# A message-passing kernel: the inputs of two MLPs go into the products whole, in f32, instead of in three bf16 parts

## The chip, the core and the metric

The kernel runs on one core of a Trainium2 chip, as one program with one launch. The metric is the device time of one execution in microseconds: the median of the runs, 749.6 us for the kernel before (three runs, 747.36 to 750.6).

## The reference

A graph has 3125 nodes of 32 features (8 scalars, 8 vectors of 3) and 53125 edges, sorted by destination. For every edge the features of its two ends are joined, weighted by the output of one small MLP on the ten edge attributes, combined with the edge's direction, passed through a second layer weighted by a second MLP on the same ten attributes, gated, and summed over the edges of each destination. A layernorm of the node's features plus that sum is the output. What concerns this case is the first layer of both MLPs:

```python
def _mlp(emb, w1, w2):                      # emb: (E, 10)
    h = jax.nn.relu(emb @ w1 / jnp.sqrt(jnp.float32(w1.shape[0])))
    return h @ w2 / jnp.sqrt(jnp.float32(w2.shape[0]))
...
w = _mlp(emb, fc1_w1, fc1_w2)               # (E, 512), first layer of weights
s_t = a1 * (einsum('eu,euw->ew', s1, Wss) + einsum('eu,euw->ew', vdot1, Wvv))
v_t = a1 * (einsum('eu,euw->ew', s1, Wsv)[:, :, None] * sh1[:, None, :]
            + einsum('euk,euw->ewk', v1, Wvs))
w2 = _mlp(emb, fc2_w1, fc2_w2)              # (E, 384), second layer of weights
...
x = layernorm(x + segment_sum(edge_out * norm[:, None], edge_dst))
```

## The kernel before

The edges are padded to 104 blocks of 512 (four tiles of 128). The program writes the order of each engine out by hand: a loop over steps `i` from -5 to 104, in which each engine does its part of several blocks at once. Engines wait for each other through semaphores only.

For block `m` the features at the sources are gathered by GpSimd (four indirect DMAs), those at the destinations come from a window of 42 node rows by a matmul with a one-hot matrix (`rows`, `spread_places`, `spread_edges`). GpSimd multiplies in the direction (`directions`), VectorE sums (`sum_along`), TensorE turns the features (`turn_features`, L966), ScalarE copies them (`copy_f`). TensorE's `first_layer(m)` (L1058) writes banks 0 to 3 of PSUM, VectorE's `products(m)` (`p`, L751) multiplies these with the hidden layer h1, and TensorE sums them with `sum_1(m)` (L978) into bank 7. ScalarE copies that as bf16 three times (`part_of_v`, L528), and two matmuls (`less_part`, L985) take the rounded parts off in between, so that the three copies hold the value in three bf16 parts. `repeat(m)` (L1014) spreads them over banks 0 to 3 again, `products2(m)` (`z`, L789) multiplies with h2, `sum_2(m)` (L996) sums, `copy_u`, `turn` (L1038) and VectorE's `gates`, `gate_sums`, `gated`, `outputs` finish the edge, and `over_nodes` (L1006) and `accumulate` add to the nodes. Since `p` and `z` share banks 0 to 3, `repeat` of a block waits for the next block's `p`, and `first_layer` of the block after that waits for this `z`.

The hidden layers h1 and h2 come from `hidden_1(m)` (L1045) into bank 5 and `hidden_2(m)` (L1051) into bank 6. Each is one bf16 matmul over 90 rows (in three strips at partitions 0, 32 and 64): the inputs are split into three bf16 parts that add up to the f32 value, and so are the weights (`w_first`). ScalarE applies the relu to each (L534, L540).

The split is made 12 blocks at a time: SP loads 120 rows of f32 inputs (`load_super`), ScalarE rounds them, GpSimd subtracts, ScalarE rounds the rest, GpSimd subtracts again (`part_of_emb` L550, `rest_of_emb` L394 and L397), and SP stores the three parts into the scratch tensor `e_dram` (`store_super`). For each block `load_emb` then loads the three parts three times, one for each strip, into one of three buffers `emb`. The first stretch is split in the fill, before the loop; block 0's load is issued by ScalarE's own queue (L583, L588).

In the fill VectorE further makes constants (selection matrices, scaled weights, normalised edge directions), the nodes are stored in three bf16 parts in scratch, from where the windows are loaded, and the one-hot places are stored and loaded. Some constants are made while the loop runs: `late_constants` at step 0, and the directions of the edges behind block 15 in eight steps at steps -2, -2, 0, 0, 0, 1, 1, 1 (L651 to L665).

Of the kernel before, what the change touches and what calls it, by code (L numbers as in the profile page):

```python
# [13 lines left out]
N = 3125  # L14
# [23 lines left out]
FIRST = 8  # L38
STRIPES = ((0, 112), (112, P))
# [8 lines left out]
def program(nc, xp, xt, src_t, dst_t, dst_rows, base_col, bases_row, emb, vec_t, wgt, w1, w2a, w2b, out):  # L48
    ctx = ExitStack()
    with ctx:  # L50
# [27 lines left out]
        w_first = sb("w_first", [96, 2, 128], BF16)  # L78
# [15 lines left out]
        e_dram = nc.dram_tensor("e_dram", (PARTS, NB * HID, BE), BF16, kind="Internal").ap()  # L94
# [52 lines left out]
        w1_s = early(96, 2 * 128).rearrange("p (n c) -> p n c", n=2)  # L147
        w1_mid = early(96, 128).bitcast(BF16).rearrange("p (n c) -> p n c", n=2)
# [37 lines left out]
        weights_loaded = sem("weights_loaded")  # L186
# [26 lines left out]
        e_loaded = sem("e_loaded")  # L213
        e_part_ready = sem("e_part_ready")
        e_rest_ready = sem("e_rest_ready")
        e_stored = sem("e_stored")
        emb_zeroed = sem("emb_zeroed")
# [55 lines left out]
        def _(sp):  # L273
            def load_window(m):
                if m >= 3:
                    sp.wait_ge(rows_done, m - 2)
                base = sp.value_load(bases[0:1, m:m + 1], min_val=0, max_val=N - 1)
# [17 lines left out]
            def load_super(q):  # L295
                rows = min(SB, NB - SB * q) * HID
                if q >= 1:
                    sp.wait_ge(e_part_ready, PARTS * q)
                sp.dma_start(e_in[0:rows], emb[SB * HID * q:SB * HID * q + rows, :]).then_inc(e_loaded, 16)

            def store_super(q):
                rows = min(SB, NB - SB * q) * HID
# [41 lines left out]
            for i in STEPS:  # L344
# [4 lines left out]
                if i >= 1 and i % SB == 1 and i // SB + 1 < SUPERS:  # L349
                    load_super(i // SB + 1)  # L350
# [284 lines left out]
        def _(dve):  # L635
# [178 lines left out]
            for i in STEPS:  # L814
# [16 lines left out]
                if real(i + 2):  # L831
                    sum_along(i + 2)
# [364 lines left out]
```

## Time and profile before

| | |
|---|---|
| median of three runs | 749.6 us (747.36 to 750.6) |
| the profiled execution | 750.19 us, span of the trace 748.4 us |
| VectorE busy | 691.4 us, 92% |
| TensorE busy (matmuls) | 660.6 us, 88% |
| ScalarE busy | 560.6 us, 75% |
| GpSimd busy | 528.0 us, 71% |
| mean granted TensorE clock | 0.965 of full speed |

The span is that of one execution under the profiler, from the first to the last instruction. Busy time is the union of an engine's instructions; a busy TensorE need not be at its peak. A group's idle time is the time the engine stood just before its instructions, with the instruction that ended most of it. The granted clock is a share of the full 2.4 GHz; 0.5 is 1.2 GHz.

### The profile page before, as it was taken

What the parts mean: (1) busy time and instruction counts of PE and PEld (TensorE: products, weight loads), DVE (VectorE), ACT (ScalarE), POOL (GpSimd) and SP (SyncE); (2) the same over time, 40 slices, a digit from 0 to 9 for tenths busy, and PEclk for the clock granted to TensorE, in tenths of its full rate; (3) what the DMA queues carried; (4) which work ended last, traced back from release to release, by engine and by line L of the source; (5) the groups of instructions that cost most, each with busy time, mean ns of one, the idle gap of its engine ahead of it and who ended that gap; (6) DMA issues with size and microseconds to landing.
All of it is one profiled execution on the core that took longest, in us unless ns stands there. A gap on an engine that the chain in (4) does not pass through costs nothing.

```text
span 748.4 us, 19251 instructions
## 1 busy us (share of the span) xinstructions
PE 660.6 (88%) x5905; PEld 287.2 (38%) x6006; DVE 691.4 (92%) x1231; ACT 560.6 (75%) x1281; POOL 528.0 (71%) x653
## 2 busy tenths in 40 slices
PE   3369999999999999999999999999999999999974
PEld 2113344444444444444443344344433443444322
DVE  7488999999999999999999999999999999999974
ACT  3248888787888887888888878888888788888741
POOL 5686888778876887688768876887678877887100
PEclk7569999999999999999999999999999999999997
DMA  5411211221111112121112111212121111111000
GB/s 131 111 34 46 47 32 29 42 42 28 29 43 40 37 29 42 24 47 29 42 28 48 30 43 23 48 29 44 27 48 29 30 34 39 27 28 28 12 1 23
DMA packets 45821, 28.49 MB, mean 38 GB/s; under 512 B 23298, under 2 KB 43940, under 8 KB 45720
## 3 DMA queue, kind: packets, MB, share of 16 engines
q1 hardware_dynamic: 31402, 19.43, 10.1%
q0 software_dynamic: 13312, 6.84, 6.7%
q8 instruction: 52, 0.85, 0.5%
q10 hardware_dynamic: 1006, 0.96, 0.5%
q14 instruction: 49, 0.40, 0.2%
HBM read 22.46 MB, written 4.74 MB: 36 GB/s over the span
## 4 chain that ended last, share of the span: by engine, by line
DVE 49%; PE 37%; issue 5%; DVEq 2%; ACT 1%; POOL 1%; ACTq 0%
DVE p_s L751 23%; DVE z_s L789 19%; PE ps L1058 16%; PE ps L978 5%; PE ps L996 4%; PE ps L1038 2%; DVE m L805 2%; DVEq L757 2%; DVE m L800 2%; PE ps L966 2%; PE ps L985 1%; PE ps L1014 1%; PE ps L1051 1%; PE ps L1006 1%; PE ps L1045 1%
## 5 line engine op out<-in xcount | busy, mean ns | idle before, releaser
L374 POOL DMA_INDIRECT xs<-in_xp,src_i x416 | 401.1, 964 | 115.3 <-issue 103.9
L751 DVE TENSOR_TENSOR p_s<-ps,h 128x2048 f32<-128x2048 f32 x104 | 238.3, 2292 | 22.6 <-PE ps L1058 22.0
L789 DVE TENSOR_TENSOR z_s<-ps,h 128x2048 f32<-128x2048 f32 x104 | 237.4, 2282 | 1.2 <-PE ps L1014 1.2
L528 ACT CAST v_s<-ps 128x512 bf16<-128x512 f32 x312 | 182.1, 584 | 49.4 <-PE ps L978 44.3
L1058 PE MATMUL ps<-f,w_f 32*128 32x512 f32 x832 | 120.4, 646 | 36.9 <-DVE z_s L789 29.5
L996 PE MATMUL ps<-z_s,w_z 128*32 128x512 f32 x832 | 111.5, 608 | 3.0 <-DVE z_s L789 2.5
L978 PE MATMUL ps<-p_s,sum_m 128*32 128x512 f32 x832 | 112.5, 610 | 0.6 <-DVE p_s L751 0.5
L494 ACT COPY f<-ps 128x512 f32<-128x512 f32 x104 | 61.0, 587 | 41.4 <-PE ps L966 41.4
L416 POOL TENSOR_TENSOR along<-fe,r 128x192 f32<-128x192 f32 x104 | 54.1, 521 | 33.0 <-ACT fe L506 26.6
L1038 PEld LDWEIGHTS ps<-ident,u 128*128 128x128 f32 x416 | 44.0, 141 | 87.1 <-issue 87.0
L534 ACT ACTIVATE h<-ps 128x512 f32<-128x512 f32 x104 | 62.2, 598 | 19.4 <-PE ps L1045 12.0
L540 ACT ACTIVATE h<-ps 128x512 f32<-128x512 f32 x104 | 62.2, 598 | 13.5 <-PE ps L1051 8.3
L488 ACT ACTIVATE oht<-ps 126x512 bf16<-126x512 f32 x104 | 62.4, 600 | 11.7 <-POOL e_part L397 5.3
L500 ACT COPY u<-ps 128x512 f32<-128x512 f32 x104 | 61.1, 588 | 13.1 <-PE ps L996 2.5
L1038 PE MATMUL ps<-ident,u 128*128 128x128 f32 x416 | 68.5, 287 | 0.0
L966 PE MATMUL ps<-ident,fe 128*128 128x128 f32 x416 | 63.5, 276 | 4.6 <-ACT ohs L523 4.5
L985 PEld LDWEIGHTS ps<-v_s,less 128*128 128x128 bf16 x208 | 19.9, 96 | 90.0 <-ACT v_s L528 72.2
L417 POOL TENSOR_TENSOR fe<-fe,r 128x192 f32<-128x192 f32 x104 | 54.0, 519 | 0.0
L966 PEld LDWEIGHTS ps<-ident,fe 128*128 128x128 f32 x416 | 49.2, 143 | 7.4 <-issue 6.2
L1006 PEld LDWEIGHTS ps<-ohs,eo_all 128*32 128x32 f32 x832 | 25.3, 108 | 69.1 <-issue 66.7
L1058 PEld LDWEIGHTS ps<-f,w_f 32*128 32x128 f32 x832 | 35.5, 186 | 34.4 <-issue 34.4
L1014 PE MATMUL ps<-v_s,rep_m 32*128 32x512 bf16 x416 | 41.2, 387 | 6.7 <-DVE p_s L751 6.6
(129 smaller groups left out, 855.8 us busy)
## 6 DMA issues: line engine op xcount, KB each, us to landing
emb<-e_dram SPq DMA_DIRECT2D x309, 30.0 KB
xs<-in_xp,src_i POOLq DMA_INDIRECT x416
e_dram<-e_part SPq DMA_DIRECT2D x7, 360.0 KB
e_in<-in_emb SPq DMA_DIRECT2D x8, 240.0 KB
window<-x_dram SPq DMA_DIRECT2D x104, 7.9 KB
eo_all<-in_vec_t SPq DMA_DIRECT2D x1, 528.0 KB, 5.0
x_dram<-eo_all SPq DMA_DIRECT2D x1, 525.0 KB
place<-place_dram SPq DMA_DIRECT2D x26, 20.0 KB
```

Source lines behind the costliest of these rows:

```text
L374: nc.gpsimd.indirect_dma_start(xs_r[n][:, t, :], None, xp, bass.IndirectOffsetOnAxis(src_i[:, m * T + t:m * T + t + 1], axis=0)).then_inc( ...
L488: nc.scalar.activation(oht_r[m % 2][:], oht_ps, ACT.Relu).then_inc(oht_copied, 1)
L528: nc.scalar.copy(v_s[:], v_ps).then_inc(v_step, 1)
L534: nc.scalar.activation(h1_r[m % 2][:], h1_ps, ACT.Relu, scale=1.0 / math.sqrt(10.0)).then_inc(h1_ready, 1)
L540: nc.scalar.activation(h2_r[m % 3][:], h2_ps, ACT.Relu, scale=1.0 / math.sqrt(10.0)).then_inc(h2_ready, 1)
L751: nc.vector.tensor_tensor(p_s[:], ps[:, 0:4, :], h1_r[m % 2][:].unsqueeze(1).to_broadcast([128, 4, BE]), ALU.mult).then_inc(p_done, 1)
L789: nc.vector.tensor_tensor(z_s[:], ps[:, 0:4, :], h2_r[k % 3][:].unsqueeze(1).to_broadcast([128, 4, BE]), ALU.mult).then_inc(z_done, 1)
L966: last = nc.tensor.transpose(f_ps[:, TE * t:TE * t + TE], fe_r[m % 2][:, t].rearrange("p g c -> p (g c)"), ident[:])
L978: last = nc.tensor.matmul(v_ps[32 * g:32 * g + 32], sum_m[:].rearrange("p n c -> p (n c)"), p_s[:, g, :], start=True, stop=True)
L996: last = nc.tensor.matmul(s2_ps[32 * g:32 * g + 32], w_z[:, min(g, 1), :], z_s[:, g, :], start=True, stop=True)
L1038: last = nc.tensor.transpose(ps[:, bank, TE * t:TE * t + TE], u_r[k % 2][:, TE * t:TE * t + TE], ident[:])
L1058: last = nc.tensor.matmul(ps[:, g, :], w_f[32 * g:32 * g + 32], f_r[m % 2][32 * g:32 * g + 32], start=True, stop=True)
```

## The change

The inputs are no longer split. `load_emb` loads the ten f32 rows of a block twice, at partitions 0 and 32, straight from the input tensor. The weights are the ten f32 rows of each MLP at the same partitions (`w_whole`). `hidden_1` is an f32 product of the rows at 0, `hidden_2` of those at 32, so the two stand on two row groups of TensorE, and `hidden_1(i+1)` moves from behind `rows` to right behind `hidden_2(i)`. Gone are the scratch tensor, its loads and stores, the splits on ScalarE and GpSimd, the zeroing of `emb`, and the split of the weights on VectorE.

The fill is reordered with it: SP reads the first three window bases into registers ahead; ScalarE and VectorE put the second part of x before that of the places; GpSimd gathers blocks 0 and 1 in one go and later blocks in other steps; VectorE's `repeat_constants` move to step -2, `second_weights` to step 0, `late_constants` to step 2, and the steps of the late directions to 0, 1, 3, 3, 3, 4, 4, 4.

```diff
+WHOLE = 3
-        emb_r = [sb(f"emb{n}", [96, BE], BF16) for n in range(3)]
-        e_in = sb("e_in", [SB * HID, BE])
-        e_rest = sb("e_rest", [SB * HID, BE])
-        e_part = sb("e_part", [SB * HID, PARTS, BE], BF16)
+        emb_r = [sb(f"emb{n}", [32 + HID, BE]) for n in range(WHOLE)]
+        w_whole = sb("w_whole", [32 + HID, 128])
...
             def load_emb(m):
-                sp.wait_ge(e_stored, 16 * (m // SB + 1))
-                if m >= 3:
-                    sp.wait_ge(h2_done, m - 2)
-                for first in (0, 32, 64):
-                    sp.dma_start(emb_r[m % 3][first:first + PARTS * HID], e_dram[:, m * HID:m * HID + HID, :]
-                                 ).then_inc(emb_loaded[m % 3], 16)
+                if m >= WHOLE:
+                    sp.wait_ge(h2_done, m - WHOLE + 1)
+                for first in (0, 32):
+                    sp.dma_start(emb_r[m % WHOLE][first:first + HID], emb[m * HID:m * HID + HID, :]
+                                 ).then_inc(emb_loaded[m % WHOLE], 16)
...
-            gather(0, 0, 3)
-            rest_of_emb(0, 0)
-            gather(0, 3, T)
+            gather(0, 0, T)
+            gather(1, 0, T)
...
-            act.wait_ge(e_part_ready, PARTS)
-            act.dma_start(e_dram[:, 0:SB * HID, :].rearrange("n r e -> r n e"), e_part[0:SB * HID]).then_inc(e_stored, 16)
             copy_oht(0)
-            act.wait_ge(emb_zeroed, 1)
-            act.wait_ge(e_stored, 16)
-            for first in (0, 32, 64):
-                act.dma_start(emb_r[0][first:first + PARTS * HID], e_dram[:, 0:HID, :]).then_inc(emb_loaded[0], 16)
...
+                if i == -2:
+                    repeat_constants()
                 if i == 0:
+                    second_weights()
+                if i == 2:
                     late_constants()
...
-                for step, at_step in enumerate((-2, -2, 0, 0, 0, 1, 1, 1)):
+                for step, at_step in enumerate((0, 1, 3, 3, 3, 4, 4, 4)):
...
             def hidden_1(m):
...
-                nc.tensor.matmul(h1_ps, w_first[:, 0, :], emb_r[m % 3][:], start=True, stop=True).then_inc(h1_done, 1)
+                nc.tensor.matmul(h1_ps, w_whole[0:HID], emb_r[m % WHOLE][0:HID], start=True, stop=True).then_inc(h1_done, 1)
...
             def hidden_2(m):
...
-                nc.tensor.matmul(h2_ps, w_first[:, 1, :], emb_r[m % 3][:], start=True, stop=True).then_inc(h2_done, 1)
+                nc.tensor.matmul(h2_ps, w_whole[32:32 + HID], emb_r[m % WHOLE][32:32 + HID], start=True, stop=True).then_inc(h2_done, 1)
...
                 if real(i):
                     hidden_2(i)
+                if real(i + 1):
+                    hidden_1(i + 1)
                 if real(i):
                     sum_1(i)
...
-                if real(i + 1):
-                    hidden_1(i + 1)
                 if real(i):
                     less_part(i, 0)
```

TensorE in a steady block, before, from `repeat` to the first layer (`ps` is PSUM, the names behind the arrow are what is read):

```order
L1014 MATMUL ps<-v_s,rep_m 128x512 x4
L1051 MATMUL ps<-emb,w_first 128x512
L978 MATMUL ps<-p_s,sum_m 32x512 x4
L1006 MATMUL ps<-ohs,eo_all 32x42 x4
L956 MATMUL ps<-spread,place 128x42 x4
L1026 MATMUL ps<-window,oht 128x32 x4
L1045 MATMUL ps<-emb,w_first 128x512
L985 MATMUL ps<-v_s,less 128x512
L1058 MATMUL ps<-f,w_f 128x512 x4
```

And now, where both hidden layers read `w_whole` (here L973 is hidden_2, L967 hidden_1, L899 sum_1, L906 less_part, L980 the first layer):

```order
L934 MATMUL ps<-v_s,rep_m 128x512 x4
L973 MATMUL ps<-emb,w_whole 128x512
L967 MATMUL ps<-emb,w_whole 128x512
L899 MATMUL ps<-p_s,sum_m 32x512 x4
L926 MATMUL ps<-ohs,eo_all 32x42 x4
L877 MATMUL ps<-spread,place 128x42 x4
L946 MATMUL ps<-window,oht 128x32 x4
L906 MATMUL ps<-v_s,less 128x512
L980 MATMUL ps<-f,w_f 128x512 x4
```

hidden_1 has moved from ahead of less_part to ahead of sum_1; nothing else in the block has moved.

VectorE from the second `sum_along` after the first `p` to the second `p`, before (L739 to L746 are `late_constants`, L656 to L660 directions, `h_0` and `h_1` tell the blocks apart):

```order
L783 TENSOR_REDUCE fe<-along 128x4x16
L739 TENSOR_SCALAR w_z<-w_z 128x64
L740 TENSOR_SCALAR w_z<-w_z 128x8
L741 CAST iota<-iota_i 128x125
L743 CAST dst_f<-dst_i 128x416
L744 MEMSET acc 128x3200
L745 TENSOR_REDUCE strip_sum<-ident 128x32
L746 TENSOR_SCALAR centre<-strip_sum 128x32
L656 RECIPROCAL eo_all<-eo_all 128x352
L658 TENSOR_TENSOR eo_all<-eo_all 128x352
L660 TENSOR_TENSOR eo_all<-eo_all 128x352
L751 TENSOR_TENSOR p_s<-ps,h_1 128x2048
```

And now, from the same place over the second `p` to the third (L668 is `p`, L706 `z`, L653 and L654 `second_weights`, L574 and L576 the first two steps of the directions):

```order
L700 TENSOR_REDUCE fe<-along 128x4x16
L653 TENSOR_SCALAR w_z<-w_z 128x64
L654 TENSOR_SCALAR w_z<-w_z 128x8
L574 TENSOR_TENSOR r<-eo_all 128x352x3
L668 TENSOR_TENSOR p_s<-ps,h_1 128x2048
L706 TENSOR_TENSOR z_s<-ps,h_0 128x2048
L700 TENSOR_REDUCE fe<-along 128x4x16
L576 TENSOR_REDUCE eo_all<-r 128x352
L668 TENSOR_TENSOR p_s<-ps,h_0 128x2048
L706 TENSOR_TENSOR z_s<-ps,h_1 128x2048
```

The eight instructions of the constants and directions that stood between the first two `p` now stand behind the third and later ones; two scalings of weights and one product have taken their place.

ScalarE in the fill, before, from the last part of x (L563) to the rows of block 0 (L513), with its DMAs of the split (L583, L588):

```order
L563 CAST eo_all<-eo_all 125x25x32
L550 CAST e_part<-e_rest 120x512
L581 ACTIVATE eo_all<-eo_all 128x64
L583 DMA e_dram<-e_part 120x3x512
L488 ACTIVATE oht<-ps 126x512
L588 DMA emb<-e_dram 30x1x512 x3
L523 ACTIVATE ohs<-ps 128x168
L506 COPY fe<-xs 128x16x8
L513 COPY fe<-ps 128x16x8
```

And now (L495 is the last part of x, L436 the one-hot's copy, L461 the rows of block 0):

```order
L495 CAST eo_all<-eo_all 125x25x32
L511 ACTIVATE eo_all<-eo_all 128x64
L436 ACTIVATE oht<-ps 126x512
L471 ACTIVATE ohs<-ps 128x168
L454 COPY fe<-xs 128x16x8
L461 COPY fe<-ps 128x16x8
```

The second rounding of the split, the store and the three loads are gone, and nothing has come in between.

## Rows read from the trace of the kernel before

**Rows 1.** The page's totals: busy us (share of the span) and instructions of each engine.

```profile
PE 660.6 (88%) x5905; PEld 287.2 (38%) x6006; DVE 691.4 (92%) x1231; ACT 560.6 (75%) x1281; POOL 528.0 (71%) x653
```

**Rows 2.** The page's groups: line, form, count | busy us, mean ns | idle before, releaser.

```profile
L751 DVE TENSOR_TENSOR p_s<-ps,h 128x2048 f32<-128x2048 f32 x104 | 238.3, 2292 | 22.6 <-PE ps L1058 22.0
...
L1058 PE MATMUL ps<-f,w_f 32*128 32x512 f32 x832 | 120.4, 646 | 36.9 <-DVE z_s L789 29.5
...
L978 PE MATMUL ps<-p_s,sum_m 128*32 128x512 f32 x832 | 112.5, 610 | 0.6 <-DVE p_s L751 0.5
```

**Rows 3.** Timeline of one steady block: start us, duration us, engine, line [idle before].

```profile
298.99 2.29 DVE L751 TENSOR_TENSOR p_s<-ps,h 128x2048 f32<-128x2048 f32 x1 [0.19 <-PE ps L1058]
...
301.38 0.39 PE L1014 MATMUL ps<-v_s,rep_m 32*128 32x512 bf16 x4
...
301.70 0.39 PE L1051 MATMUL ps<-emb,w_first 96*128 96x512 bf16 x1
301.86 2.28 DVE L789 TENSOR_TENSOR z_s<-ps,h 128x2048 f32<-128x2048 f32 x1
...
302.08 1.07 PE L978 MATMUL ps<-p_s,sum_m 128*32 128x512 f32 x8
...
303.20 0.59 ACT L528 CAST v_s<-ps 128x512 bf16<-128x512 f32 x1 [0.48 <-PE ps L978]
...
303.49 0.38 PE L1045 MATMUL ps<-emb,w_first 96*128 96x512 bf16 x1
303.84 0.10 PEld L985 LDWEIGHTS ps<-v_s,less 128*128 128x128 bf16 x1 [0.28 <-ACT v_s L528]
...
304.28 1.14 PE L1058 MATMUL ps<-f,w_f 32*128 32x512 f32 x8 [0.42 <-DVE z_s L789]
...
305.22 0.38 PE L940 MATMUL ps<-place,spread 5*126 5x512 bf16 x1
...
305.48 2.29 DVE L751 TENSOR_TENSOR p_s<-ps,h 128x2048 f32<-128x2048 f32 x1 [0.20 <-PE ps L1058]
...
305.52 0.39 PE L985 MATMUL ps<-v_s,less 128*128 128x512 bf16 x1
...
305.85 1.06 PE L996 MATMUL ps<-z_s,w_z 128*32 128x512 f32 x8
```

**Rows 4.** Line L751's summary: duration ns min/median/max, first and last start us.

```profile
L751 DVE TENSOR_TENSOR p_s<-ps,h x104: 2278/2292/2293, 38.0 to 715.3; 128x2048 f32<-128x2048 f32 x104
```

**Rows 5.** Timeline of VectorE: the eighth `p`.

```profile
90.93 2.29 DVE L751 TENSOR_TENSOR p_s<-ps,h 128x2048 f32<-128x2048 f32 x1 [0.20 <-PE ps L1058]
```

**Rows 6.** Timeline of the fill, ScalarE, TensorE and the DMA queues.

```profile
18.69 3.58 SPq L278 DMA_DIRECT2D window<-x_dram  x3
...
22.95 2.39 ACTq L588 DMA_DIRECT2D emb<-e_dram  x3
...
25.39 0.31 ACT L523 ACTIVATE ohs<-ps 128x168 f32<-128x168 f32 x1 [4.89 <-issue]
...
26.07 0.29 PE L1026 MATMUL ps<-window,oht 126*128 126x32 bf16 x4
...
32.27 0.30 ACT L506 COPY fe<-xs 128x128 f32<-128x128 f32 x1 [4.67 <-DMA xs<-in_xp,src_i]
...
37.97 2.29 DVE L751 TENSOR_TENSOR p_s<-ps,h 128x2048 f32<-128x2048 f32 x1 [0.47 <-PE ps L1058]
```

**Rows 7.** DMA issues by line: KB each, median us from issue to landing.

```profile
w_z<-in_w2b SPq DMA_DIRECT2D x1, 32.0 KB, 2.2
```

**Rows 8.** Busy time by stretch: us, busy (count) of each engine, granted clock, DMA share, GB/s.

```profile
30.00:40.00 10.00, 5.94 (x27) 2.69 (x27) 4.91 (x4) 4.59 (x13) 8.27 (x11) 0.50 0.29 73
```

**Rows 9.** Groups by line and form, VectorE's late constants and directions: busy us, mean ns.

```profile
L744 DVE MEMSET acc<- 128x3200 f32 x1 | 2.7, 2725 | 0.6 <-issue 0.6
...
L656 DVE RECIPROCAL eo_all<-eo_all 128x352 f32<-128x352 f32 x1 | 2.3, 2345 | 0.0
...
L665 DVE TENSOR_TENSOR r<-eo_all 128x1056 f32<-128x1056 f32 x1 | 1.3, 1259 | 0.0
```

More of the change, by code:

```diff
@@ L276, in load_window @@
                     sp.wait_ge(rows_done, m - 2)
-                base = sp.value_load(bases[0:1, m:m + 1], min_val=0, max_val=N - 1)
+                    base = sp.value_load(bases[0:1, m:m + 1], min_val=0, max_val=N - 1)
+                else:
+                    base = first_bases[m]
                 sp.dma_start(window_r[m % 3][:], x_dram[bass.ds(base, WIN), :, :].rearrange("m n c -> (m n) c")
@@ L348, in _ @@
                     load_window(i + 5)
[L349 to L353 removed]
+                if real(i + 3) and i + 3 >= WHOLE:
                     load_emb(i + 3)
@@ L670, in _ @@
             setup[0] += 1
-            for n in range(3):
-                last = nc.vector.memset(emb_r[n][:], 0.0)
-            last.then_inc(emb_zeroed, 1)
             dve.wait_ge(pool_consts, 5)
@@ L729, in _ @@
-            link(nc.vector.tensor_tensor(of_part[:, 1:2], of_part[:, 1:2], of_part[:, 2:3], ALU.add))
-            link(nc.vector.tensor_tensor(of_part[:, 0:1], of_part[:, 0:1], of_part[:, 2:3], ALU.add))
-            nc.vector.tensor_scalar(less[0][:], ident[:], of_part[:, 1:2], -1.0, ALU.mult, ALU.mult).then_inc(rep_step, 1)
-            for g in range(4):
-                link(nc.vector.tensor_scalar(sel_g[:, g, :], sel_w[:], of_group[:, g:g + 1], of_part[:, 0:1], ALU.mult, ALU.mult))
-                nc.vector.tensor_copy(rep_m[:, g], sel_g[:, g, :].unsqueeze(1).to_broadcast([128, 16, 8])).then_inc(rep_step, 1)
@@ L736, in late_constants, with repeat_constants @@
-            def late_constants():
-                dve.wait_ge(weights_loaded, 48)
+            def repeat_constants():
+                link(nc.vector.tensor_reduce(of_group[:], ident[:].rearrange("p (g c) -> p g c", g=4), AX.X, ALU.add))
+                link(nc.vector.tensor_reduce(of_part[:], ident[:].rearrange("p (g n c) -> p n g c", g=4, n=4), AX.XY, ALU.add))
+                nc.vector.tensor_scalar(less[1][:], ident[:], of_part[:, 2:3], -1.0, ALU.mult, ALU.mult).then_inc(rep_step, 1)
+                link(nc.vector.tensor_tensor(of_part[:, 0:1], of_part[:, 0:1], of_part[:, 1:2], ALU.add))
+                link(nc.vector.tensor_tensor(of_part[:, 1:2], of_part[:, 1:2], of_part[:, 2:3], ALU.add))
+                link(nc.vector.tensor_tensor(of_part[:, 0:1], of_part[:, 0:1], of_part[:, 2:3], ALU.add))
+                nc.vector.tensor_scalar(less[0][:], ident[:], of_part[:, 1:2], -1.0, ALU.mult, ALU.mult).then_inc(rep_step, 1)
+                for g in range(4):
+                    link(nc.vector.tensor_scalar(sel_g[:, g, :], sel_w[:], of_group[:, g:g + 1], of_part[:, 0:1], ALU.mult, ALU.mult))
+                    nc.vector.tensor_copy(rep_m[:, g], sel_g[:, g, :].unsqueeze(1).to_broadcast([128, 16, 8])).then_inc(rep_step, 1)
```

132 lines of the change are left out of this document (33 added, 99 removed).

## The prediction

> **What bounds the kernel now.** I read the page's totals first, then the groups by line, then one steady block, then the fill. The totals show two engines near their limit, VectorE 92% and TensorE 88% busy [rows 1]; a share is an average, so the question is which wait ends last inside a block. The groups show that VectorE's products `p` (L751, 2.29 us) wait for the first layer (L1058, 22.0 us in all, 0.2 a block), and that the first layer waits for VectorE's products `z` (29.5 of 36.9 us) [rows 2].
>
> The steady block shows that ring [rows 3]. `p` runs from 298.99 to 301.28, `repeat` (L1014) follows at 301.38, `z` runs from 301.86 to 304.14, the first layer starts at 304.28 and takes 1.14, and the next `p` starts at 305.48: a period of 6.49. Beside `z` runs a second strand, and the reader is to see how little room it has: hidden_2 (L1051) at 301.70, sum_1 (L978) 302.08 to 303.15, ScalarE's copy of `v` (L528) 303.20 to 303.79, the weights of the first less_part (L985) at 303.84, and only then the first layer in TensorE's order. The matmul of that less_part has no record here; with the 0.39 of the one at 305.52 it ends at 304.23, 0.05 before the first layer starts. The one at 305.52 ends at 305.91 and lets its successor L996 start at 305.85, 0.06 ahead of that. So the strand has 0.05 to 0.11 to spare; I take 0.10. Whatever delays sum_1 by more lengthens every block.
>
> **The change, part by part.** *The hidden layers.* hidden_2 and hidden_1 were one bf16 matmul each, 0.39 and 0.38. hidden_1 stood at 303.49 (L1045), where TensorE waits for the copy of `v` anyway, so its going from there frees nothing. Both now stand between `repeat` and sum_1, as f32 products of 10 rows on two row groups. The trace has no such pair; the nearest rows are its other f32 products. L1058 is four products on four row groups and takes 1.14 from start to end [rows 3]; its 832 records in 104 blocks are eight per block, two passes of each product, 646 ns each [rows 2]. L978 is the same on four column groups, 1.07, 610 ns a pass. If two row groups take as long as four, the pair takes 1.07 to 1.14. It can start at 301.70, as L1051 did, or earlier, as it has the 32-row shape of `repeat`: L940, which has the row shape of the L1058 ahead of it, starts at 305.22, 0.20 before L1058's end at 305.42; for the pair that would be 301.57. sum_1 has another shape and starts near the end of what is ahead of it (at 302.08 behind L1051's end at 302.09; L996 0.06 early behind L985). Low bound: 301.57 + 1.07 - 0.06 = 302.58, which delays sum_1 by 0.50; high bound: 301.70 + 1.14 = 302.84, by 0.76. A bound below nothing is the second rival's matter. I take 0.57, near the low end, as only two products' weights have to be loaded. Less the spare 0.10 that is **+0.47 us a block** (0.39 to 0.71). What stands behind sum_1 in TensorE's queue (over_nodes, spread_edges, rows, less_part) moves back with it, and the copy of `v`, for which ScalarE already idled, waits longer, so nothing hides the delay: it goes through the first layer to `p`, and VectorE's wait before `p` grows from 0.20 to about 0.67.
>
> A rule of the Trainium skill (TensorEngine Tiling (Array Packing), Key Properties) is that TensorE empties when the tiling mode changes, not when the tile does. The starts of L940 and L978 above agree with it. By it the pair starts at 301.57, without it at 301.70, and the block would be 0.13 longer.
>
> *The loads.* SP issued three DMAs of emb a block, three blocks ahead, from the scratch tensor; now it issues two straight from the input. They wait for the same hidden_2 as before and have some two blocks (13 us) of cover. Cost nothing; if one came late, hidden_1 would stand at the head of TensorE's queue ahead of sum_1 and the block would wait with it.
>
> *The split.* Every twelfth block GpSimd and ScalarE split a new stretch of inputs. From the eighth `p` at 90.93 to the last at 715.3 [rows 4, 5] there are 96 periods in 624.4 us, 6.504 on average; what they have over 6.49 is 1.4 us in all, and I let it go: -1.4.
>
> *The fill.* Before, ScalarE idled 4.89 us until 25.39, because its queue waited for the stored parts and then issued three DMAs (22.95, 2.39 long), so that the first block's rows (L1026) came only at 26.07; it idled another 4.67 until 32.27 for the gather of block 1, and the first `p` came at 37.97 [rows 6]. After, no such DMAs stand in ScalarE's queue, eight gathers go out in one go, and the window sets the first rows. The scratch copy of x is still stored behind the first places, so the window loads stay at about 18.7; with 2.2 us to land, as w_z's load had [rows 7], the rows come at about 21, 5 earlier. From there to the first `p` it was 11.9; without the 4.67, but with hidden_1 as an f32 product at the lower level of the clock (granted 0.5, 1.2 GHz, in that stretch [rows 8]: an estimated 2 x 1.07 in place of about 0.6), it is some 8.8: the first `p` at about 29.8, 8 earlier.
>
> This lead is then spent. VectorE's work on constants and directions is mostly not dropped but moved, from blocks -2 to 1 to blocks -2 to 4: late_constants to block 2 (its memset takes 2.73 after 0.6 of issue; some 4.4 with the small ones), the reciprocal (2.35) and two smaller steps to block 3 (some 4.1), the last three (1.26 the longest) to block 4 (some 2.1) [rows 9]. A block of VectorE is 6.49 - 0.20 = 6.3 in full; blocks 2 and 3 lack about 0.7 of it for what has not begun, so blocks 2 to 4 take some 10.0, 9.9 and 8.6, bound by VectorE. The two blocks ahead of them run in part at the lower level, and the gather of block 2 is now issued only behind block 1's directions: 10.5 and 8.5. Two blocks of 6.96 follow. The eighth `p` then comes at 29.8 + 19.0 + 28.5 + 13.9 = 91.2, against 90.93, so I take 0. If the clock rises sooner it is -4, if the first stretch is slower +5.
>
> **The sum**, on the profiled execution (750.19 us around a span of 748.4): 96 x 0.47 = 45.1, less 1.4, plus 0, makes 793.9. That run lies 0.6 above the median of 749.6, so 793 us. The work behind the last `p` is untouched.
>
> **The rivals.** *Passes in the program's order.* If TensorE starts no pass before the one ahead of it has started, hidden_1's first pass waits for hidden_2's second, and the pair takes three waves instead of two, 0.5 more (L1058's second wave starts 1.14 - 0.65 = 0.5 after its first). The block would be 0.97 longer, 96 x 0.97 = 93, the fill some 2 more: about 842 us. Against it: the eight passes of L1058 fit into 1.14, so those of four products go side by side, although the program lists product after product. For it: between these two products stands a wait for a semaphore, and inside L1058 none does.
>
> The Trainium skill (TensorE: Matmul & The Clock Gate, The mechanism) has matmuls strictly in order of start and end, which is this rival. L1058's 1.14 speaks against it here.
>
> *The delay is swallowed.* If the first layer stays bound by `z`, because the pair takes little more than one pass, the period stays 6.49, the 1.4 goes, and two blocks of 6.49 put the eighth `p` at 90.3: about 747 us, up to 4 less with a better fill. That is the side on which it is not slower; it decides where the pair takes under about 0.65 from its start to its end. For it: the first layer's wait is mostly put down to `z`. Against it: that names who came last, and here by 0.1; one f32 pass of 512 columns alone takes 0.61 (L978), and a product has two.
>
> **How the numbers follow.** Forecast 0.85, passes in order 0.06, swallowed 0.07, something else 0.02 (slower). The forecast's own range: 749.6 + 37.4 (0.39 a block) - 1.4 - 4 = 782 to 749.6 + 68.2 (0.71) - 1.4 + 5 = 821. With 3 on either side for the spread of the runs (747.36 to 750.6) the range is 779 to 824; the rivals lie outside. A difference under 0.5% (3.7 us) can't be told from none here. Swallowed splits into 0.04 no change and 0.03 faster, so slower is 0.93.
>
> **What would show it.** Right: `p` to `p` at 6.9 to 7.0 in the steady stretch; VectorE's wait before `p` at 0.6 to 0.7 a block, still ended by the first layer; the first layer's own wait ended by less_part or the copy of `v`, no longer by `z`; the pair 1.07 to 1.14 long; the first `p` near 30 and the eighth near 91. Wrong: a period of 6.5 (swallowed) or of 7.4 and more (in order), or an eighth `p` outside 87 to 96.

## The result: 5.4% slower, and the profile after

The kernel after takes 790.1 us (median of eight runs, 788.21 to 791.38), the kernel before 749.6 (eight runs beside them, 747.36 to 750.6): a ratio of 1.054, 95% interval 1.0525 to 1.0561. The profiled execution of after took 788.23 us around a span of 786.4, so that the spans differ by 38.0 us.

Where the 38.0 lie is read from the products `p`, one per block. Line L668's summary in after (duration ns min/median/max, first and last start) answers to [rows 4]:

```profile
L668 DVE TENSOR_TENSOR p_s<-ps,h x104: 2277/2292/2293, 28.3 to 753.1; 128x2048 f32<-128x2048 f32 x104
```

And the row of the eighth `p` in after's timeline of VectorE (start, duration, idle before) answers to [rows 5]:

```profile
92.21 2.29 DVE L668 TENSOR_TENSOR p_s<-ps,h 128x2048 f32<-128x2048 f32 x1 [0.59 <-PE ps L980]
```

From the eighth `p` to the last are 96 periods. They took 715.3 - 90.93 = 624.4 before and take 753.1 - 92.21 = 660.9 now: 36.5 more, or 0.38 a block. The eighth `p` comes 1.3 later, and what follows the last takes 0.2 more (33.3 to the end of the span, 33.1 before). Nearly all of the loss is in the steady blocks.

The page of after shows what bounds these. Its totals and its chain of waits by engine, then its groups (line, form, count, then busy us and mean ns, then idle before and releaser):

```profile
PE 692.7 (88%) x6112; PEld 298.5 (38%) x6214; DVE 686.4 (87%) x1223; ACT 554.8 (71%) x1263; POOL 505.0 (64%) x635
...
PE 78%; DVE 8%; issue 6%; ACT 4%; POOL 0%; DVEq 0%; DMA 0%; ACTq 0%
...
L668 DVE TENSOR_TENSOR p_s<-ps,h 128x2048 f32<-128x2048 f32 x104 | 238.3, 2291 | 65.5 <-PE ps L980 65.5
...
L980 PE MATMUL ps<-f,w_f 32*128 32x512 f32 x832 | 121.5, 654 | 51.6 <-ACT v_s L476 24.2
...
L967 PE MATMUL ps<-emb,w_whole 10*128 10x512 f32 x208 | 109.1, 603 | 0.0
L973 PE MATMUL ps<-emb,w_whole 10*128 10x512 f32 x208 | 107.9, 597 | 0.0
```

The same chain by engine on the page of before:

```profile
DVE 49%; PE 37%; issue 5%; DVEq 2%; ACT 1%; POOL 1%; ACTq 0%
```

The two groups of the hidden layers hold 208 records each for 104 blocks, two recorded passes for each product. VectorE's idle time ahead of `p`, nearly all of it a wait for the first layer, was 22.6 us in all and is 65.5 [rows 2]; VectorE's share fell from 92% to 87% and TensorE's stayed at 88% [rows 1], but the chain of waits, which ran through VectorE for 49% of the span and through TensorE for 37%, now runs through TensorE for 78%. So TensorE's own order of work now sets the end. What the first layer (L980) waits for is told best by the line's own summary (us, times):

```profile
  ACT v_s L476: 24.2, 46
  DVE acc L681: 22.9, 47
  DVE z_s L706: 4.1, 8
```

Before, `z` ended 29.5 of 36.9 us of that wait [rows 2]; now it ends 4.1, in eight blocks, and the copy of `v` has its place. The half put down to `acc` (L681) has to be read with care: the first layer has no wait on `acc` in the code. In the block below L681 ends at 304.11, and ScalarE's copy of `v`, which the less_part just ahead of the first layer needs, at 304.02; the summary names what came last by the profile.

One steady block of after, in the timeline (start, duration, engine, line, idle before); it answers to [rows 3]:

```profile
298.72 2.29 DVE L668 TENSOR_TENSOR p_s<-ps,h 128x2048 f32<-128x2048 f32 x1 [0.58 <-PE ps L980]
...
301.12 0.40 PE L934 MATMUL ps<-v_s,rep_m 32*128 32x512 bf16 x4
...
301.35 0.59 PE L967 MATMUL ps<-emb,w_whole 10*128 10x512 f32 x1
301.35 0.59 PE L973 MATMUL ps<-emb,w_whole 10*128 10x512 f32 x1
...
301.78 0.58 PE L967 MATMUL ps<-emb,w_whole 10*128 10x512 f32 x1
301.78 0.58 PE L973 MATMUL ps<-emb,w_whole 10*128 10x512 f32 x1
302.30 1.07 PE L899 MATMUL ps<-p_s,sum_m 128*32 128x512 f32 x8
...
303.43 0.59 ACT L476 CAST v_s<-ps 128x512 bf16<-128x512 f32 x1 [0.43 <-PE ps L899]
...
303.92 0.19 DVE L681 TENSOR_TENSOR acc<-acc,ps 128x42 f32 x1
...
304.39 1.14 PE L980 MATMUL ps<-f,w_f 32*128 32x512 f32 x8 [0.45 <-DVE acc L681]
...
305.60 2.29 DVE L668 TENSOR_TENSOR p_s<-ps,h 128x2048 f32<-128x2048 f32 x1 [0.59 <-PE ps L980]
```

The reader is to see three distances. From `repeat` to sum_1 it is 1.18 (301.12 to 302.30), where it was 0.70 (301.38 to 302.08): sum_1 comes 0.48 later in the block. The pair between them takes 1.01 to 1.02 (the rows are rounded) from 301.35 to the end of its second passes at 302.36, with both products side by side and the second passes 0.43 behind the first. From sum_1 to the next `p` it is 3.30, where it was 3.40: the strand behind sum_1 has lost its 0.10 of spare. So 0.48 - 0.10 = 0.38, and the period is 6.88 in place of 6.49; the 0.01 between the two differences lies ahead of `repeat`, which follows `p` by 2.40 now and by 2.39 before.

### The profile page after: what moved, and what is told of

Same layout as the page of the kernel before. It is cut to its first block, busy times and chain, and to the rows that moved or that the text cites. A ratio compares the mean times of both kernels' runs of the same rounds, so it can differ in the third digit from the quotient of the medians.

```text
span 786.4 us, 19390 instructions
## 1 busy us (share of the span) xinstructions
PE 692.7 (88%) x6112; PEld 298.5 (38%) x6214; DVE 686.4 (87%) x1223; ACT 554.8 (71%) x1263; POOL 505.0 (64%) x635
## 4 chain that ended last, share of the span: by engine, by line
PE 78%; DVE 8%; issue 6%; ACT 4%; POOL 0%; DVEq 0%; DMA 0%; ACTq 0%
PE ps L980 15%; PE ps L899 13%; PE ps L916 12%; PE ps L967 10%; PE ps L958 7%; PE ps L887 5%; PE ps L934 4%; PE ps L906 4%; ACT v_s L476 4%; DVE p_s L668 3%; PE ps L861 2%; PE ps L926 2%; DVE eo_all L688 1%; DVE z_s L706 1%; DVE acc L681 1%
## 5 line engine op out<-in xcount | busy, mean ns | idle before, releaser
L668 DVE TENSOR_TENSOR p_s<-ps,h 128x2048 f32<-128x2048 f32 x104 | 238.3, 2291 | 65.5 <-PE ps L980 65.5
L706 DVE TENSOR_TENSOR z_s<-ps,h 128x2048 f32<-128x2048 f32 x104 | 237.5, 2283 | 1.1 <-PE ps L934 1.0
L980 PE MATMUL ps<-f,w_f 32*128 32x512 f32 x832 | 121.5, 654 | 51.6 <-ACT v_s L476 24.2
L488 ACT ACTIVATE h<-ps 128x512 f32<-128x512 f32 x104 | 62.1, 597 | 73.6 <-PE ps L973 73.6
L899 PE MATMUL ps<-p_s,sum_m 128*32 128x512 f32 x832 | 112.5, 613 | 0.0
L967 PE MATMUL ps<-emb,w_whole 10*128 10x512 f32 x208 | 109.1, 603 | 0.0
L973 PE MATMUL ps<-emb,w_whole 10*128 10x512 f32 x208 | 107.9, 597 | 0.0
L436 ACT ACTIVATE oht<-ps 126x512 bf16<-126x512 f32 x104 | 62.1, 597 | 15.1 <-PE ps L861 4.7
L887 PE MATMUL ps<-ident,fe 128*128 128x128 f32 x416 | 63.9, 277 | 2.1 <-ACT ohs L471 2.1
L906 PEld LDWEIGHTS ps<-v_s,less 128*128 128x128 bf16 x208 | 19.8, 95 | 94.5 <-ACT v_s L476 89.3
```

Of the source, the lines that this page charges most:

```text
L668: nc.vector.tensor_tensor(p_s[:], ps[:, 0:4, :], h1_r[m % 2][:].unsqueeze(1).to_broadcast([128, 4, BE]), ALU.mult).then_inc(p_done, 1)
L706: nc.vector.tensor_tensor(z_s[:], ps[:, 0:4, :], h2_r[k % 3][:].unsqueeze(1).to_broadcast([128, 4, BE]), ALU.mult).then_inc(z_done, 1)
L887: last = nc.tensor.transpose(f_ps[:, TE * t:TE * t + TE], fe_r[m % 2][:, t].rearrange("p g c -> p (g c)"), ident[:])
L899: last = nc.tensor.matmul(v_ps[32 * g:32 * g + 32], sum_m[:].rearrange("p n c -> p (n c)"), p_s[:, g, :], start=True, stop=True)
L967: nc.tensor.matmul(h1_ps, w_whole[0:HID], emb_r[m % WHOLE][0:HID], start=True, stop=True).then_inc(h1_done, 1)
L973: nc.tensor.matmul(h2_ps, w_whole[32:32 + HID], emb_r[m % WHOLE][32:32 + HID], start=True, stop=True).then_inc(h2_done, 1)
```

## The experiments

### One recorded pass instead of two

Both hidden products read the upper halves of the f32 words, as bf16, which is one pass each. The lower 16 bits of inputs and weights are left out; instructions, loads and order stay.

```diff
+            def upper(t, first):
+                return t[first:first + HID].bitcast(BF16).rearrange("p (c n) -> p c n", n=2)[:, :, 1]
...
-                nc.tensor.matmul(h1_ps, w_whole[0:HID], emb_r[m % WHOLE][0:HID], start=True, stop=True).then_inc(h1_done, 1)
+                nc.tensor.matmul(h1_ps, upper(w_whole, 0), upper(emb_r[m % WHOLE], 0), start=True, stop=True).then_inc(h1_done, 1)
```

> The changed kernel, with both hidden layers' products reading only the upper 16 bits of each f32 input and weight (a bf16 view with a step of two), so that each is one pass instead of two, in the same place, of the same rows and columns and with the same loads. What is left out is the lower half of each number. Theory (two f32 passes ahead of sum_1 cost the 0.39 us a block): the pair takes about 0.4 instead of 1.02, sum_1 starts 0.5 to 0.6 sooner behind repeat, the first layer is bound by z again, the period is 6.45 to 6.50 and the time about 750 us (746 to 755). Rival (the place of hidden_1, the loads or ScalarE's order cost it, not the passes): the period stays above 6.7 and the time above 772 us.

Measured: 751.38 us (eight runs, 748.43 to 754.04), a ratio of 1.002 (1.0001 to 1.0039). Its timeline from `repeat` to sum_1:

```profile
304.24 0.39 PE L934 MATMUL ps<-v_s,rep_m 32*128 32x512 bf16 x4
...
304.47 0.39 PE L970 MATMUL ps<-emb,w_whole 10*128 10x512 bf16 x1
304.47 0.39 PE L976 MATMUL ps<-emb,w_whole 10*128 10x512 bf16 x1
...
304.95 1.07 PE L899 MATMUL ps<-p_s,sum_m 128*32 128x512 f32 x8
```

And the group of the first layer (L983 here) on its page:

```profile
L983 PE MATMUL ps<-f,w_f 32*128 32x512 f32 x832 | 123.3, 660 | 63.9 <-DVE z_s L706 62.4
```

sum_1 is back at 0.71 behind `repeat`, 0.47 sooner than in after (a little less than the 0.5 to 0.6 expected), the mean period is 6.495, and the first layer waits for `z` again (62.4 of 63.9 us). The move of hidden_1, the row groups, the loads and the reordered fill are all still there, so the whole loss per block goes with the second pass of the f32 products. The eighth `p` came at 94.05 in the profiled execution, 3.1 later than before: what is left to explain lies in the fill.

### hidden_1 back in its old place, still f32

```diff
                 if real(i):
                     hidden_2(i)
-                if real(i + 1):
-                    hidden_1(i + 1)
...
+                if real(i + 1):
+                    hidden_1(i + 1)
                 if real(i):
                     less_part(i, 0)
```

> The changed kernel with hidden_1 back in its old place behind rows, still an f32 product; hidden_2 stays alone ahead of sum_1. Theory (passes on different row groups run side by side, so hidden_1 costs nothing beside hidden_2, and TensorE has only 0.1 us free ahead of less_part): sum_1 starts no sooner, hidden_1's 1.02 us now stand ahead of less_part, the period is about 7.7 (7.5 to 7.8) and the time about 870 us. Rival (hidden_1's new place is what costs): sum_1 starts 0.4 sooner, the period falls to 6.5 to 6.7 and the time under 772 us.

Measured: 887.82 us, one run. The TensorE rows of a steady block:

```profile
305.06 0.39 PE L934 MATMUL ps<-v_s,rep_m 32*128 32x512 bf16 x4
305.29 1.02 PE L973 MATMUL ps<-emb,w_whole 10*128 10x512 f32 x2
306.24 1.07 PE L899 MATMUL ps<-p_s,sum_m 128*32 128x512 f32 x8
...
307.73 1.12 PE L967 MATMUL ps<-emb,w_whole 10*128 10x512 f32 x2
```

hidden_2 alone takes 1.02, what the pair took, and sum_1 stands 1.18 behind `repeat`, as in after. hidden_1 now takes its own 1.12 further on. So the second product of the pair costs nothing beside the first, and of the two places hidden_1 is the cheaper in beside hidden_2. The median period is 7.65, 0.77 over after. The time missed the expectation by some 18 us: the mean of the 96 periods is 7.85, since twelve blocks took 8.7 to 9.7, two of them from 188.91 to 207.46. The busy times by stretch show the clock there (stretch, its length, then PE, PEld, DVE, ACT, POOL busy with counts, granted clock, DMA share, GB/s):

```profile
188.00:192.00 4.00, 4.00 (x32) 1.64 (x26) 3.09 (x5) 3.48 (x10) 2.55 (x4) 1.00 0.07 8
...
196.00:200.00 4.00, 4.00 (x18) 0.89 (x18) 2.00 (x1) 2.39 (x8) 2.57 (x4) 0.50 0.06 6
```

The granted clock fell to half in the middle of the steady stretch, with TensorE busy before and after. It fell in six such places. What sets it off isn't settled by these runs.

### Half a product more

The first 256 columns of hidden_1 are computed twice; the pair has half a product more behind it.

```diff
-                nc.tensor.matmul(h1_ps, w_whole[0:HID], emb_r[m % WHOLE][0:HID], start=True, stop=True).then_inc(h1_done, 1)
+                nc.tensor.matmul(h1_ps, w_whole[0:HID], emb_r[m % WHOLE][0:HID], start=True, stop=True)
+                nc.tensor.matmul(h1_ps[:, 0:256], w_whole[0:HID], emb_r[m % WHOLE][0:HID, 0:256], start=True, stop=True).then_inc(h1_done, 1)
```

> The changed kernel with half of hidden_1's product done once more (256 of the 512 columns, the same values into the same place). Theory (every bit of TensorE's time ahead of sum_1 goes into the block one to one): two passes of 256 columns, half of the 0.43 that a pass of 512 takes from its start to the next one's, so the pair is 0.43 longer, the period 7.31 (7.2 to 7.35) and the time about 831 us. Rival (some of it finds room beside VectorE or ScalarE): the period grows by less than 0.2 and the time stays under 811 us.

Measured: 830.04 us, one run. Its timeline:

```profile
302.34 0.59 PE L968 MATMUL ps<-emb,w_whole 10*128 10x256 f32 x2
302.86 1.06 PE L899 MATMUL ps<-p_s,sum_m 128*32 128x512 f32 x8
```

sum_1 starts 1.61 behind `repeat` (at 301.25), 0.43 later than in after: the two short passes hold TensorE for as long as one pass of 512 columns, which is followed by the next after 0.43. The period is 7.31, also 0.43 over after. sum_1's delay goes into the period one for one: there is nothing spare left behind it.

### The pair behind sum_1

The same two products, moved from ahead of sum_1 to right behind it; once with nothing else, once with the late constants at the old steps as well.

```diff
-                if real(i):
-                    hidden_2(i)
-                if real(i + 1):
-                    hidden_1(i + 1)
                 if real(i):
                     sum_1(i)
+                if real(i):
+                    hidden_2(i)
+                if real(i + 1):
+                    hidden_1(i + 1)
```

> The kernel after, with both f32 hidden products moved from ahead of sum_1 to right behind it; nothing else differs. Theory (what costs is only that the pair stands ahead of sum_1, on the strand from p through the copy of v to the first layer; behind sum_1 it fills time in which TensorE waits for that copy): sum_1 comes some 0.35 behind the start of repeat instead of 1.18, the copy of v is 0.8 earlier, and the pair takes the place of the 0.25 to 0.45 for which TensorE now waits ahead of less_part and the first layer; the period is 6.6 to 6.75, the time 763 to 778. Rival (TensorE is now bound by the sum of its own work, so that the order does not matter): the wait ahead of the first layer goes and TensorE is busy 95% or more, but the period stays at 6.8 to 6.95 and the time at 783 to 797.

> The same move of the pair behind sum_1, with late constants and directions at the steps of the kernel before as well. If the two add up, it is 6 to 9 us faster than the kernel with the move alone: by the theory 755 to 771, by the rival 775 to 790. It beats the kernel before (749.5) only if the period comes to 6.55 or less.

Measured: 994.01 us (three runs, 993.32 to 994.03) and 993.30 (three runs, 991.46 to 994.09). Both the theory and its rival are wrong, by some 200 us. The timeline of the first from `repeat` to over_nodes, in a block at the upper level of the clock:

```profile
413.44 0.40 PE L934 MATMUL ps<-v_s,rep_m 32*128 32x512 bf16 x4
...
414.13 1.07 PE L899 MATMUL ps<-p_s,sum_m 128*32 128x512 f32 x8 [0.29 <-DVE m L722]
...
415.13 0.69 PE L973 MATMUL ps<-emb,w_whole 10*128 10x512 f32 x1
...
416.28 0.60 ACT L488 ACTIVATE h<-ps 128x512 f32<-128x512 f32 x1 [2.15 <-PE ps L973]
...
416.78 0.58 ACT L476 CAST v_s<-ps 128x512 bf16<-128x512 f32 x1
...
417.02 0.28 PE L926 MATMUL ps<-ohs,eo_all 128*32 128x42 f32 x8 [0.77 <-ACT h L488]
```

And the group of over_nodes on its page:

```profile
L926 PE MATMUL ps<-ohs,eo_all 128*32 128x42 f32 x832 | 29.6, 214 | 78.5 <-ACT h L488 76.5
```

Moving the pair set up two waits that neither theory had. The matmuls of over_nodes (L926) write into the bank of hidden_2's result (bank 6, by the wait on `h2_ready` in the code), and wait until ScalarE's relu (L488) has read it. In after that relu ran beside sum_1 (302.41 to 303.01) and was done when over_nodes came at 303.18; now nothing lies between the pair and over_nodes, and TensorE stands still for 0.77 in every block (78.5 us in all). Against the block of after: sum_1 0.49 sooner behind `repeat`, over_nodes 2.01 later behind sum_1 (2.89 in place of 0.88), the first layer 0.30 sooner behind over_nodes: 1.22 more, a period of 8.10 here.

The second wait is on ScalarE. Its program has this relu ahead of the copy of `v`, so the copy, which was to come 0.8 earlier, waits for the pair as well: it starts at 416.78, 1.58 behind the end of sum_1, where in after it follows sum_1 by 0.06 (303.43 behind 303.37). That puts it 1.03 later behind `repeat` than in after, and the less_part and the first layer need it. So without the wait of over_nodes alone the block would gain only some 0.2: in after the first layer starts 0.37 behind the end of the copy, which here would be 417.73 instead of 417.93 (an estimate; no run takes the two waits apart). sum_1 between the pair and over_nodes is cover for the relu on both engines, and so the place ahead of sum_1 isn't a free choice.

The mean over all blocks is 8.96. The granted clock is 0.88 to 0.90 in each 100 us of the steady stretch, and what the mean has over 8.10 goes with it.

### The fill: late constants at the old steps

In after the third and the fourth `p` lie 13.18 apart, which no step of the forecast had. VectorE's timeline of that stretch in after:

```profile
45.85 2.29 DVE L668 TENSOR_TENSOR p_s<-ps,h 128x2048 f32<-128x2048 f32 x1 [0.31 <-PE ps L980]
...
54.29 0.37 DVE L700 TENSOR_REDUCE fe<-along 128x64 f32<-128x192 f32 x1 [3.34 <-POOL fe L379]
...
55.69 2.73 DVE L661 MEMSET acc<- 128x3200 f32 x1 [0.61 <-issue]
...
59.03 2.28 DVE L668 TENSOR_TENSOR p_s<-ps,h 128x2048 f32<-128x2048 f32 x1
```

GpSimd's timeline there, with the end of the directions:

```profile
53.73 0.52 POOL L379 TENSOR_TENSOR fe<-fe,r 128x192 f32<-128x192 f32 x1
```

TensorE's next row, and behind it the busy times by stretch (columns as above):

```profile
61.37 0.61 PE L934 MATMUL ps<-v_s,rep_m 32*128 32x512 bf16 x4 [6.00 <-DVE p_s L668]
```

```profile
55.00:60.00 5.00, 0.37 (x4) 0.13 (x2) 4.35 (x5) 0.59 (x1) 4.07 (x6) 0.76 0.11 16
60.00:65.00 5.00, 3.63 (x16) 0.91 (x16) 4.90 (x9) 0.60 (x1) 3.93 (x5) 0.50 0.10 15
```

VectorE waits 3.34 for GpSimd's directions of block 4, which stand behind eleven gathers in GpSimd's order (from 39.78 to 53.24, each 0.94 to 0.99 long with 0.30 of issue between them). Then come the late constants with their memset of 2.73, ahead of `p` in VectorE's order. Meanwhile TensorE has nothing: it is busy 0.37 of 5 us and idles 6.00 before `repeat`, and its clock falls back to the lower level. The experiment puts the late constants and the late directions back at the steps of the kernel before; the f32 pair stays.

```diff
-                if i == 2:
+                if i == 0:
                     late_constants()
...
-                for step, at_step in enumerate((0, 1, 3, 3, 3, 4, 4, 4)):
+                for step, at_step in enumerate((-2, -2, 0, 0, 0, 1, 1, 1)):
```

(ScalarE's one step for the late directions moves from step 2 to -1 with them.)

> The changed kernel with VectorE's late constants and late directions at the steps at which the kernel before has them (late_constants at step 0, the directions at -2, -2, 0, 0, 0, 1, 1, 1, ScalarE's square root for them at step -1); all else as changed. Theory (these instructions of VectorE, moved to steps 2 to 4, cost what the early first products had won; at steps 0 and 1 they fit into VectorE's 5.7 us of waiting for the second first layer): the first products 0 to 1 us later than 28.3, the eighth at 83 to 86 instead of 92.2, the time about 782 us (780 to 785). Rival (GpSimd's gathers set the first blocks): the eighth products come no sooner than 90 and the time stays within 2 us of 790.

Measured: 781.43 us (two runs, 781.08 and 781.78), a ratio of 1.0424 (1.0394 to 1.0455). VectorE's row of the eighth `p` in its timeline, then one stretch of its busy times:

```profile
85.47 2.29 DVE L668 TENSOR_TENSOR p_s<-ps,h 128x2048 f32<-128x2048 f32 x1 [0.58 <-PE ps L980]
```

```profile
55.00:60.00 5.00, 4.39 (x38) 2.20 (x39) 3.41 (x7) 4.21 (x10) 4.06 (x6) 1.00 0.36 99
```

The eighth `p` comes 6.7 sooner, at 85.47; TensorE is busy 4.39 of the same 5 us and the clock is at its upper level. So the new places of the constants and directions cost after 6 to 9 us (by the eighth `p` and by the medians), and its fill is worse than it need be, though the first `p` comes ten us sooner than before.

### The fill: directions ahead of gathers

Whether the wait for GpSimd or the constants make the 13.18 was asked by itself: the directions of block 4 stand ahead of the three gathers of block 6, the constants stay late.

```diff
-                        if real(i + 5):
+                        if real(i + 5) and i >= 2:
                             gather(i + 5, 0, 3)
                         if real(i + 3):
                             directions(i + 3)
                         if real(i + 5):
-                            gather(i + 5, 3, T)
+                            gather(i + 5, 0 if i == 1 else 3, T)
```

> The kernel after with one change: at step 1 GpSimd makes the directions of block 4 ahead of the three gathers of block 6 instead of behind them; the late constants stay where the kernel after has them. Theory (the 13.18 between the third and the fourth product of the position is VectorE's wait of 3.34 for those directions, plus the constants behind it, and nothing else was ready to cover it): VectorE's sum along the directions comes right behind the second product, near 51 instead of 54.29, the fourth product near 55.6 instead of 59.03, the period there 9.8, and the three to four us are kept to the end: eighth product at 88.5 to 89.5, time 786 to 788, a ratio of about 1.049. Rival (the directions are late for another reason, the copies of ScalarE ahead of them, or the first layer of that block would hold VectorE anyway): the fourth product stays at 57.5 or later, eighth product at 91 or later, time 789 to 791.

Measured: 787.41 us (four runs, 786.08 to 787.75), a ratio of 1.0495 (1.0471 to 1.0520), just under that of after. In VectorE's timeline `z`, the sum along the directions and the next `p`:

```profile
53.44 2.29 DVE L706 TENSOR_TENSOR z_s<-ps,h 128x2048 f32<-128x2048 f32 x1 [2.10 <-PE ps L934]
55.64 0.36 DVE L700 TENSOR_REDUCE fe<-along 128x64 f32<-128x192 f32 x1
...
60.19 2.28 DVE L668 TENSOR_TENSOR p_s<-ps,h 128x2048 f32<-128x2048 f32 x1
```

Then one stretch of the busy times, first of this run and then of after:

```profile
40.00:45.00 5.00, 4.38 (x20) 1.30 (x19) 4.28 (x4) 1.80 (x4) 3.78 (x5) 0.50 0.09 14
```

```profile
40.00:45.00 5.00, 4.06 (x33) 1.65 (x35) 4.50 (x4) 3.02 (x6) 3.78 (x5) 0.94 0.11 18
```

The time came out as the theory had it, the trace did not. The wait for the directions is gone, as said (no idle time before L700). But the third `p` came at 49.05 instead of 45.85: the clock was still granted at 0.50 from 40 to 45, where after had 0.94. The edit can't have set that, since the first instruction that it puts in another place, GpSimd's directions of block 4, starts only at 49.58, and the engines do the same work in the same order until then; TensorE starts the `repeat` at which after shows the upper level at 41.38 in after and at 41.47 here. So the moment at which the clock rises moved single blocks of the fill by some 3 us between these two profiled executions, and the edit is not the cause.

The fourth `p` is at 60.19, and the eighth at 91.65, the rival's numbers. From the third to the fourth it is 11.14 instead of 13.18: the 3.34 are gone, but at the lower clock `z` waited 2.10 for `repeat` where in after it waited 0.50, which gives 1.60 back. So the wait for the directions is worth some 3.3 to 3.6 of the 13.18, an estimate from these two profiles, and what is left (9.5 to 9.8) is near the 10.0 of the forecast.

### Two versions that beat both kernels

The first takes blocks 0 to 3 as after does and all others as before does (three bf16 parts, in stretches of 12 from block 4), with the late constants at the old steps. It leaves nothing of the computation out.

```diff
+FIRST_SPLIT = 4
...
             def load_emb(m):
+                if m >= FIRST_SPLIT:
+                    k = m - FIRST_SPLIT
+                    sp.wait_ge(e_stored, 16 * (k // SB + 1))
...
+                    for first in (0, 32, 64):
+                        sp.dma_start(embs_r[k % 3][first:first + PARTS * HID], e_dram[:, m * HID:m * HID + HID, :]
+                                     ).then_inc(split_loaded[k % 3], 16)
+                    return
```

> The first four blocks take the first MLP layers as the kernel after does (whole f32 inputs), with late constants and directions at the steps of the kernel before; all blocks from the fifth on take them as the kernel before does (inputs split into three bf16 parts, in stretches of 12). Nothing of the computation is left out. Theory (the change costs 0.38 a block in the steady state because the f32 pair ends 0.48 later, and its fill would be worth some 5 us if it were kept without the late constants): the steady period is that of the kernel before, 6.49 to 6.50, its eighth product of the position is at 84 to 86.5, VectorE's wait for the first layer is about 0.2 a block again, and the time is 742 to 746, a ratio of 0.990 to 0.996. Rival: the split of the first stretch, now worked into the fill beside the whole inputs, takes from ScalarE, GpSimd and the transfers what the whole inputs saved; then the eighth product comes at 90 or later and the time is 749 to 753.

Measured: 742.94 us (five runs, 741.55 to 743.93), a ratio of 0.992 (0.9905 to 0.9935): 0.8% faster than before, clear of the spread of the runs.

The second is the one-pass kernel with the late constants at the old steps; it leaves out the lower 16 bits, as above.

> Both first MLP products read only the upper 16 bits of the f32 inputs and weights (the lower 16 bits are left out), so each takes one pass, and late constants and directions stand at the steps of the kernel before. If the two costs found so far (0.38 a block for the second pass, and some 7 to 8 us of the fill for the late constants) add up and hang on nothing else, the period is 6.49 to 6.50, the eighth product of the position is at 85 to 87, and the time is 751.4 less 7.5 to 9, that is 742 to 744, a ratio of 0.990 to 0.993. Rival: with the shorter pair the late fill was covered by another wait (GpSimd's gathers), so that the steps of the constants do not matter; then the eighth product is at 91 to 94 and the time is 748 to 752.

Measured: 740.12 us (five runs, 739.49 to 741.49), a ratio of 0.9883 (0.9867 to 0.9899). The eighth `p` in VectorE's timeline of the first, then of the second:

```profile
83.36 2.29 DVE L768 TENSOR_TENSOR p_s<-ps,h 128x2048 f32<-128x2048 f32 x1 [0.20 <-PE ps L1091]
```

```profile
82.92 2.29 DVE L668 TENSOR_TENSOR p_s<-ps,h 128x2048 f32<-128x2048 f32 x1 [0.20 <-PE ps L983]
```

Both have the wait of 0.20 before `p` that the kernel before had [rows 5], and are 7.6 and 8.0 us ahead of it at this point. In the second, the steps of the constants are worth more (751.4 to 740.1) than in after (790.1 to 781.4). Both expectations set the eighth `p` too late, by 0.6 and by 2.1, and the second kernel is 1.9 faster than the fastest that was expected of it.

## Why the prediction came out as it did, step by step

The forecast was 793 us (779 to 824) and the time is 790.1. On the profiled execution it was 793.9 against 788.2, so the sum was 5.7 too high: 7.2 too much in the steady blocks, 1.3 too little at the eighth `p`, 0.2 in the tail.

- *The strand with 0.10 to spare.* Held. The distance from sum_1 to the next `p` shrank by 0.10, and what was beyond it went into the period in full; half a product more lengthened it by another 0.43.
- *The size of the delay: mis-sized.* This term of the sum was taken as 0.57 (0.50 to 0.76) and measured 0.48, below its low end. The pair takes 1.02, not 1.07 to 1.14: the four products of L978 and L1058, from which it was taken, are slower than two. Taking the low end over the middle was the right way to lean, and not far enough. The start 0.23 behind that of `repeat` (0.19 and 0.32 had been the ends) and sum_1's start 0.06 ahead of the pair's end came as derived from the neighbouring rows. Less the spare, the shown block is 0.39 longer in place of 0.47: 7 us of the 793.
- *The hiccups of the split.* The mean of the later periods is 6.88 like the block shown, so the 1.4 us went.
- *The loads.* Hidden, as said: the two groups of the pair have no idle time ahead of them.
- *The fill: its total close, its steps not.* Costed at 0 (-4 to +5), it is +1.3. The first rows came at 20.16 (21 forecast) and the first `p` at 28.26 (29.8). The next two blocks took 10.77 and 6.82 (10.5 and 8.5), the second with the clock already up (granted 0.94 from 40 to 45). Then one block took 13.18 where 10.0 stood, the two after it 9.92 and 9.56 (9.9 and 8.6). The failed step is the one that counted VectorE's own work in these blocks and took them as bound by it. It left out that VectorE's sum_along waits there 3.34 for GpSimd's directions behind eleven gathers, and that TensorE, left without work, falls back to its lower clock. The third `p` came some 3 sooner than forecast, and the block behind it took 3.2 more; the two errors cancelled, which is luck and not a hit.
- *The rivals.* Passes in the program's order (842) did not happen: hidden_1's first pass starts with hidden_2's at 301.35, ahead of hidden_2's second at 301.78, although a wait on a semaphore stands between the two products. The delay was not swallowed; the one-pass kernel shows where that rival would have been right, with a pair of 0.39 and a period of 6.495.

The Trainium skill's rule of strict order in start and end (TensorE: Matmul & The Clock Gate, The mechanism) does not agree with the rows of this pair where they are taken pass by pass (301.35 for both first passes, 301.78 for both second ones), and the measurement decides. The rule of the Trainium skill that TensorE empties when the tiling mode changes, not when the tile does (TensorEngine Tiling (Array Packing), Key Properties) agrees with them: the pair starts 0.17 before the recorded end of `repeat` (301.35 against 301.52).

*What would show it*, as announced: a period of 6.9 to 7.0 (6.88, a hair under it), a wait before `p` of 0.6 to 0.7 (0.58 to 0.59 in the block shown, just under it), ended by the first layer (yes), the first layer's own wait no longer ended by `z` (yes), a pair of 1.07 to 1.14 (1.02, under it), the first `p` near 30 and the eighth near 91 (28.26 and 92.21).

## What to carry to other kernels

An engine's share of busy time did not say what this change costs; the spare of one strand, read off a steady block, did to within 0.09 us a block: an f32 product's second pass, put on that strand, costs each block what it adds there less the spare. Two products on different row groups cost as one here, but before such a pair is moved, see which later instruction waits for the engine that empties its result, and what that engine has in its program behind it, for what stands between them may be the only cover. In a fill, work moved to later steps has to be set against what other engines wait for there: here TensorE ran dry in that wait and fell to its lower clock as well.

## What the runs showed of the hardware

- Two f32 products of ten rows on two row groups run side by side pass by pass, 1.02 us for both; alone, hidden_2 takes the same 1.02. A pass of 512 columns follows the one before by 0.43 at the upper level of the clock.
- After TensorE was busy only 0.37 of 5 us in the fill, its granted clock was 0.50 in the next 5. With hidden_1 apart, it also fell to 0.50 in the steady stretch, at 96% busy, six times in the run; with the pair behind sum_1 its mean was 0.87 to 0.90 in every 100 us of the steady stretch, in both runs, at 86% to 87% busy. Where after has 92% busy it is 1.00 throughout. The cause is open.
- In the fill the clock rose at different times in two kernels whose work was the same up to that point: from 40 to 45 us 0.94 was granted in after, and 0.50 with the directions moved, where the first moved instruction starts at 49.58.
